# Softmax maxima carried by GpSimd copies instead of matmuls, and a context split in three parts placed by round

## The edit

The maxima of a round are copied by GpSimd, quarter by quarter, side by side into 32 partitions, reduced there by VectorE, and copied back to the four quarters by GpSimd. TensorE and ScalarE have no part in it. The context is loaded and split in three column parts (768, 384 and 450 columns). GpSimd's casts and subtractions stand in its program behind the maxima of named rounds; so do its pieces of the next block.

```diff
-COLS = [(0, 384), (384, 384), (768, 418), (1186, 416)]
-HALVES = [(0, 768), (768, S)]
+COLS = [(0, 384), (384, 384), (768, 384), (1152, 450)]
+THIRDS = [(0, 768), (768, 1152), (1152, SP)]
...
-EVENTS = {... 7: [("v", 2), ("k", 1, 0), ("k", 1, 1)],
-          8: [("k", 1, 2), ("k", 1, 3)], ...}
+EVENTS = {... 7: [("v", 2), ("k", 1, 0)],
+          8: [("k", 1, 1), ("k", 1, 2), ("k", 1, 3)], ...}
-HIGH_AT = 4
+HIGH_AT = {3: 1, 4: 2}
+FIRST_SPLITS = {3: ["high0", "high1", "low0"], 4: ["low1", "low2"], 5: ["low3", "low4", "low5"]}
+SPLITS = {1: ["high0", "high1"], 2: ["low0"], 3: ["low1"], 4: ["low2", "low3"], 5: ["low4", "low5"]}
+ZERO_AT, ROOT_AT, TWICE_AT = (3, 1), (5, 0), (6, 1)
...
         load_bias(4)
         load_context(1, 0)
         load_bias(5)
+        load_context(1, 1)
+        load_context(1, 2)
         load_bias(6)
         load_bias(7)
-        load_context(1, 1)
...
-        for b in range(1, B):
-            for i in range(KC):
+        def move_tops(R):
+            pool.wait_ge(s_read, NR * (R + 1))
+            if R >= 2:
+                pool.wait_ge(neg_ready, R - 1)
+            for a in range(QS_PARTS):
+                if a:
+                    pool.wait_ge(tops_moved, QS_PARTS * R + a)
+                nc.gpsimd.tensor_copy(by_quarter[R % 2][:, a, :], top[R % 2][a * QR:(a + 1) * QR, :]).then_inc(tops_moved, 1)
+
+        def spread_tops(R):
+            pool.wait_ge(neg_ready, R + 1)
+            pool.wait_ge(tops_moved, QS_PARTS * (R + 1))
+            if R >= 2:
+                pool.wait_ge(exp_done, NR * (R - 1))
+            for a in range(QS_PARTS):
+                if a:
+                    pool.wait_ge(neg_spread, QS_PARTS * R + a)
+                nc.gpsimd.tensor_copy(neg_max[R % 2][a * QR:(a + 1) * QR, :], neg_row[R % 2][:, :]).then_inc(neg_spread, 1)
+
+        def split_context(b, what):
+            i = int(what[-1])
+            if what[:-1] == "high":
                 context_high(b, i)
-            for i in range(2 * KC):
+                pool.wait_ge(c_high[i // KC], KC * b + i % KC + 1)
+            else:
                 context_low(b, i)
+                pool.wait_ge(c_ready, NTHIRD * KC * b + i + 1)
+
+        for R in range(NROUND):
+            b, s = divmod(R, ROUNDS)
+            splits = {} if b == B - 1 else SPLITS if b else FIRST_SPLITS
+            if b == B - 1:
+                meanwhile(pool, s, 0)
+            move_tops(R)
+            spread_tops(R)
+            pool.wait_ge(neg_spread, QS_PARTS * (R + 1))
+            for what in splits.get(s, []):
+                split_context(b + 1, what)
+            if b == B - 1:
+                meanwhile(pool, s, 1)
...
         def project(b, event):
-            pe.wait_ge(c_ready, 2 * KC * b + KC * (half_of(event) + 1))
+            pe.wait_ge(c_ready, NTHIRD * KC * b + KC * (thirds_of(event)[-1] + 1))
...
         def step(R):
             n, g = divmod(R, GROUPS)
-            turn_tops(R)
             if R + 1 < NROUND:
                 score(R + 1)
-            spread_tops(R)
...
-        def keep_spread(R):
-            act.wait_ge(neg_spread, R + 1)
-            nc.scalar.copy(neg_max[R % 2][:, :], small_bank[:, spread_at[R % 2]]).then_inc(neg_kept, 1)
-            act.wait_ge(neg_kept, R + 1)
+        def wait_largest(R):
+            act.wait_ge(neg_spread, QS_PARTS * (R + 1))
...
         def largest(R):
-            dve.wait_ge(tops_turned, R + 1)
+            dve.wait_ge(tops_moved, QS_PARTS * (R + 1))
             if R >= 2:
-                dve.wait_ge(neg_spread, R - 1)
-            nc.vector.tensor_reduce(neg_row[R % 2][0:NR, :], small_bank[0:NR, tops_at].rearrange("p (a q) -> p q a", a=QS_PARTS),
+                dve.wait_ge(neg_spread, QS_PARTS * (R - 1))
+            nc.vector.tensor_reduce(neg_row[R % 2][:, :], by_quarter[R % 2][:, :, :].rearrange("q a r -> q r a"),
                                     AX.X, ALU.max, negate=True).then_inc(neg_ready, 1)
```

More of the change, by code:

```diff
@@ L34 @@
 SP = S + 1
-COLS = [(0, 384), (384, 384), (768, 418), (1186, 416)]
-HALVES = [(0, 768), (768, S)]
+COLS = [(0, 384), (384, 384), (768, 384), (1152, 450)]
+THIRDS = [(0, 768), (768, 1152), (1152, SP)]
+NTHIRD = len(THIRDS)
 NCOL = len(COLS)
@@ L42 @@
 SUM_TILES = (range(0, 7), range(7, ST))
-PARTS = [(k, slice(*of)) for of in ((0, HALVES[1][0]), (HALVES[1][0], SP)) for k in range(KC)]
+PARTS = [(k, slice(*of)) for of in THIRDS for k in range(KC)]
 FIRST_EVENTS = {0: [("k", 1, 0), ("k", 1, 1), ("v", 0)], 1: [("v", 1), ("v", 2), ("k", 1, 2)], 2: [("k", 1, 3), ("v", 3), ("v", 4)],
                 3: [("v", 5), ("v", 6)]}
-EVENTS = {4: [("k", 0, 0), ("k", 0, 1), ("v", 0)], 5: [("v", 1)], 6: [("k", 0, 2), ("k", 0, 3)], 7: [("v", 2), ("k", 1, 0), ("k", 1, 1)],
-          8: [("k", 1, 2), ("k", 1, 3)], 9: [("v", 3)], 10: [("v", 4)], 11: [("v", 5), ("v", 6)]}
+EVENTS = {4: [("k", 0, 0), ("k", 0, 1), ("v", 0)], 5: [("v", 1)], 6: [("k", 0, 2), ("k", 0, 3)], 7: [("v", 2), ("k", 1, 0)],
+          8: [("k", 1, 1), ("k", 1, 2), ("k", 1, 3)], 9: [("v", 3)], 10: [("v", 4)], 11: [("v", 5), ("v", 6)]}
 LAST_EVENTS = {4: [("k", 0, 0), ("k", 0, 1), ("v", 0)], 5: [("v", 1), ("v", 2)], 6: [("k", 0, 2), ("k", 0, 3)],
                7: [("k", 1, 0), ("k", 1, 1), ("k", 1, 2)], 8: [("k", 1, 3), ("v", 3), ("v", 4)], 9: [("v", 5)], 10: [("v", 6)]}
-HIGH_AT = 4
+HIGH_AT = {3: 1, 4: 2}
+FIRST_SPLITS = {3: ["high0", "high1", "low0"], 4: ["low1", "low2"], 5: ["low3", "low4", "low5"]}
+SPLITS = {1: ["high0", "high1"], 2: ["low0"], 3: ["low1"], 4: ["low2", "low3"], 5: ["low4", "low5"]}
 EVENTS_OF_BATCH = KC * NCOL + TB
@@ L113, in in_order, with thirds_of @@
     return [("k", 0, j) for j in range(NCOL)] * (b == 0) + sum((FIRST_EVENTS if b == 0 else events).values(), [])
-def half_of(event):
-    return int(event[2] >= NCOL // 2 if event[0] == "k" else PARTS[0][1].stop < min(2 * event[1] + 2, ST) * P)
+def thirds_of(event):
+    at, end = (COLS[event[2]][0], sum(COLS[event[2]])) if event[0] == "k" else (2 * event[1] * P, min((2 * event[1] + 2) * P, SP))
+    return [i for i, (first, stop) in enumerate(THIRDS) if at < stop and first < end]
 def rows_of(t):
@@ L180, in cross_attention @@
     top = [sb(late, f"top{r}", [P, NR]) for r in range(2)]
-    neg_row = [sb(late, f"neg_row{r}", [P, QR]) for r in range(2)]
+    by_quarter = [sb(late, f"by_quarter{r}", [QR, QS_PARTS, NR]) for r in range(2)]
+    neg_row = [sb(late, f"neg_row{r}", [QR, NR]) for r in range(2)]
     neg_max = [sb(late, f"neg_max{r}", [P, NR]) for r in range(2)]
@@ L189, in cross_attention @@
     score_bank, proj_bank, out_bank, small_bank = bank[0:4], bank[4:6], bank[6], bank[7]
-    folded_at, sums_at, tops_at = slice(P, P + NR * HD), slice(P + NR * HD, P + NR * HD + NR), slice(0, P)
-    spread_at = [slice(P + NR * r, P + NR * (r + 1)) for r in range(2)]
+    folded_at, sums_at = slice(P, P + NR * HD), slice(P + NR * HD, P + NR * HD + NR)
     heads_at = slice(BANK - P, BANK)
@@ L199, in cross_attention @@
     xT_filled, xT_kept, q_filled, q_kept = sem("q_xT_filled"), sem("q_xT_kept"), sem("q_filled"), sem("q_kept")
-    c_loaded, c_high, c_ready = [sem(f"c_loaded{i}") for i in range(2 * KC)], [sem(f"c_high{i}") for i in range(2)], sem("c_ready")
+    c_loaded, c_high, c_ready = [sem(f"c_loaded{i}") for i in range(NTHIRD * KC)], [sem(f"c_high{i}") for i in range(NTHIRD)], sem("c_ready")
     p_filled, p_kept = sem("c_projected"), sem("c_projection_kept")
     s_filled, s_read = sem("s_filled"), sem("s_read")
-    tops_turned, neg_ready, neg_spread, neg_kept = sem("tops_turned"), sem("neg_ready"), sem("neg_spread"), sem("neg_kept")
+    tops_moved, neg_ready, neg_spread = sem("tops_moved"), sem("neg_ready"), sem("neg_spread")
     exp_done, turned = sem("exp_done"), sem("turned")
@@ L216, in bank_of, with last_of_third @@
         return proj_bank[before_projection(b, event) % 2]
-    def last_of_half(b, half):
-        return max(b * EVENTS_OF_BATCH + n + 1 for n, event in enumerate(in_order(b)) if half_of(event) == half)
+    def last_of_third(b, i):
+        return max(b * EVENTS_OF_BATCH + n + 1 for n, event in enumerate(in_order(b)) if i in thirds_of(event))
     def keys_of(n):
@@ L251, in sync, with load_context @@
         chunked = lambda ap: ap.rearrange("(k p) n -> p k n", p=P)
-        def load_context(b, half):
+        def load_context(b, third):
             if b:
-                sp.wait_ge(p_filled, last_of_half(b - 1, half))
-            for i, (k, cols) in list(enumerate(PARTS))[half * KC:(half + 1) * KC]:
+                sp.wait_ge(p_filled, last_of_third(b - 1, third))
+            for i, (k, cols) in list(enumerate(PARTS))[third * KC:(third + 1) * KC]:
                 sp.dma_start(raw_c[:, k, cols], dram["ctxT"][b, k, :, cols]).then_inc(c_loaded[i], 16)
@@ L265, in sync @@
         sp.dma_start(raw_wk[:, :, :], chunked(dram["wk"])).then_inc(wk_loaded, 16)
-        load_context(0, 0)
-        load_context(0, 1)
+        for third in range(NTHIRD):
```

(45 more changed lines are left out.)

## What the kernel has to compute

```python
k = jnp.einsum('bld,dhk->blhk', inputs_kv, wk) + bk
v = jnp.einsum('bld,dhk->blhk', inputs_kv, wv) + bv
q = q / jnp.sqrt(jnp.asarray(HEAD_DIM, dtype=q.dtype))
logits = jnp.einsum('bqhd,bkhd->bhqk', q, k)
logits = logits + bias.astype(logits.dtype)
attn = jax.nn.softmax(logits, axis=-1)
ctx = jnp.einsum('bhqk,bkhd->bqhd', attn, v)
```

## Where the time went without the edit

| what | value |
|---|---|
| median of 3 runs | 357.51 us (356.58 to 357.71) |
| the profiled execution's own time | 358.31 us |
| its span on the slowest core | 356.4 us |
| busy: TensorE, VectorE, ScalarE, GpSimd | 323.2, 259.4, 225.5, 37.6 us |
| 39 to 90 us (51 us): TensorE, VectorE, ScalarE busy | 49.84, 44.64, 41.41 us |
| 142 to 193 us (51 us): the same | 43.96, 41.75, 33.29 us |
| GpSimd cast of 128x768 | 0.83 us |
| from the issue of a part of the context to its landing | 4.9 to 5.0 us |

### One profiled run, no edit

One profiled execution on the slowest core, in us unless ns is written; L12 is line 12 of the kernel. 1 busy time (PEld: TensorE's weight loads), 2 busy tenths in 40 slices (PEclk: granted clock), 3 DMA queues, 4 the chain that ended last, 5 costly groups with the idle time before them and its releaser, 6 DMA issues.

```text
span 356.4 us, 9952 instructions; the slowest of 8 cores (351.8 to 356.4 us)
## 1 busy us (share of the span) xinstructions
PE 323.2 (91%) x4064; PEld 273.9 (77%) x4064; DVE 259.4 (73%) x619; ACT 225.5 (63%) x664; POOL 37.6 (11%) x38
## 2 busy tenths in 40 slices
PE   1659999999999999997598869999999999999997
PEld 0537877776777778784377647888899999999996
DVE  2534888899979998789965556576248879998862
ACT  2525789887978788786553616548444977865460
POOL 1010054050213204000220001000000000000000
PEclk9966999999999999999589969999999999999999
DMA  6991392030302030005616070006037655664000
GB/s 152 313 298 50 84 342 83 4 90 3 99 4 90 2 99 5 2 2 122 247 23 217 2 243 0 0 3 210 28 120 251 189 181 209 235 237 120 0 2 29
DMA packets 21356, 39.08 MB, mean 110 GB/s; under 512 B 2752, under 2 KB 15168, under 8 KB 21184
## 3 DMA queue, kind: packets, MB, share of 16 engines
q1 hardware_dynamic: 20608, 38.19, 33.3%
q10 hardware_dynamic: 704, 0.27, 0.3%
HBM read 38.19 MB, written 0.26 MB: 108 GB/s over the span
## 4 chain that ended last, share of the span: by engine, by line
PE 82%; DVE 8%; issue 3%; DMA 3%; ACT 1%; SPq 1%; POOL 0%; DVEq 0%; ACTq 0%
PE bank L320 20%; PE bank L1332 11%; PE bank L1293 11%; PE bank L388 7%; PE bank L357 6%; PE bank L788 5%; PE bank L853 4%; DMA raw_c<-in_ctxT 3%; DVE probs L557 3%; PE bank L365 2%; PE bank L1275 2%; PE bank L815 2%; DVE PT L572 2%; PE bank L1315 2%; PE bank L370 2%
## 5 line engine op out<-in xcount | busy, mean ns | idle before, releaser
L496 ACT ACTIVATE probs<-probs,neg_max 128x416 f32<-128x416 f32 x128 | 81.0, 634 | 1.0
L557 DVE CUSTOM_DVE_ANT_0 probs<-bank,bias 128x416 f32<-128x416 f32 x128 | 67.8, 585 | 7.0 <-PE bank L357 5.8
L572 DVE STREAM_TRANSPOSE PT<-probs 128x832 f32<-128x832 f32 x64 | 66.2, 1034 | 7.5 <-PE bank L388 6.7
L1373 ACT ACTIVATE h_raw<-bank,b 128x256 f32<-128x256 f32 x56 | 25.1, 534 | 14.9 <-PE bank L1293 14.9
L357 PE MATMUL bank<-KT,QM 32*32 32x416 f32 x1024 | 33.5, 555 | 0.8 <-ACT KT L474 0.8
L1192 DVE TENSOR_TENSOR w_low<-raw_w,w_high 128x2048 fp32r<-128x2048 f32 x14 | 32.0, 2287 | 1.0 <-ACT w_high L1349 0.8
L1293 PE MATMUL bank<-allT_high,w_high 128*128 128x256 f32 x112 | 31.6, 282 | 0.0
L1332 PE MATMUL bank<-w_high,hT_high 128*128 128x256 f32 x112 | 31.5, 281 | 0.0
L1332 PE MATMUL bank<-w_high,hT_low 128*128 128x256 f32 x112 | 31.4, 281 | 0.0
L1332 PE MATMUL bank<-w_low,hT_high 128*128 128x256 f32 x112 | 31.4, 281 | 0.0
L1293 PE MATMUL bank<-allT_high,w_low 128*128 128x256 f32 x112 | 31.4, 280 | 0.0
(11 more groups left out here) (148 smaller groups left out, 756.3 us busy)
## 6 DMA issues: line engine op xcount, KB each, us to landing
raw_w<-in_w SPq DMA_DIRECT2D x16, 1024.0 KB, 7.2
bias<-in_bias SPq DMA_DIRECT2D x8, 832.0 KB, 13.8
raw_c<-in_ctxT SPq DMA_DIRECT2D x8, 417.0 KB, 5.0
raw_c<-in_ctxT SPq DMA_DIRECT2D x8, 384.0 KB, 4.9
a_wo<-in_a_wo SPq DMA_DIRECT2D x1, 2048.0 KB, 10.3
a_wq<-in_a_wq SPq DMA_DIRECT2D x1, 1536.0 KB, 12.2
b<-in_b SPq DMA_DIRECT2D x1, 1024.0 KB, 4.7
a_wk<-in_a_wk SPq DMA_DIRECT2D x1, 512.0 KB, 5.3
```

Of the source, the lines that this page charges most:

```text
L496: nc.scalar.activation(probs[R % 2][:, r, :], probs[R % 2][:, r, :], ACT.Exp, bias=neg_max[R % 2][:, r:r + 1], accum_out=total[:, R % TOTA ...
L557: nc.vector.tensor_tensor_reduce(probs[R % 2][:, r, :], score_bank[r][:, 0:ST * QR], bias[:, R % ROUNDS, r, :], 1.0, LOWEST, ALU.add, ALU. ...
L572: nc.vector.transpose(PT[:, slot_of(R) // 2, slot_of(R) % 2, parts, :].rearrange("p r q -> p (r q)"), probs[R % 2][:, parts, :].rearrange( ...
L1373: last = nc.scalar.activation(to[:, half, :], up_bank[q][:, half * TOK:(half + 1) * TOK], ACT.Relu, bias=b1[:, e, 2 * q + half:2 * q + hal ...
```

## Measured

The kernel now needs 1.2% less time.

The changed kernel takes 353.07 us (median of 5 runs, 351.7 to 354.0) against 357.51 us: a ratio of 0.988 with an interval of 0.984 to 0.992, 4.4 us less. Its profiled execution took 352.8 us, with a span of 351.2 us on the slowest core. All ratios are of runs in the faster of the chip's two states; in the slower one the cores of a die show a lower granted clock.

What follows compares the result with a forecast made beforehand. TensorE bounds the overlapping batches, VectorE is next. Rounds 0 to 3 -2 us, round 4 +4, 23 rounds up to 27 -8, last four about nothing: -6 us, 351.5 us, range 345.5 to 358.5, chance 0.68 for faster.

Steps and rivals of the forecast that it cites:

- That TensorE is nearly always busy and its time for the maxima is the gain: While batches overlap: TensorE nearly always busy, 4.83 us per round; of 0.57 us for the maxima, 0.35 to 0.45 can be had.
- Rounds 0 to 3, -2 us: First batch, the rounds before the stall: together 2 us shorter.
- Four GpSimd copies take 0.7 to 1.0 us, and the path from the last maximum to the exponentials 2.1 to 2.4 us: New path of the maxima: copies 0.17 to 0.25 us each, first four hidden; exponentials 2.1 to 2.4 us after last maximum, before 2.01.
- A subtraction of 768 columns fitted in between: GpSimd, later batches: a context subtraction of 768 columns, 1.83 us, fits after the spreading in a round.
- Round 4, +4 us: First batch: projections need the second subtraction, which stands behind round 4's maxima; TensorE waits 3.5 to 4.5 us, summed as +4.
- The 23 rounds up to 27, -0.35 us each, -8 us: Rounds after round 4 up to 27: each 0.35 us shorter from TensorE's freed time, 8 us in all.
- VectorE's full round of 4.38 us: Next limit after TensorE: VectorE works without a gap from 113.38 to 117.76; a smaller reduction may save 0.1 us.
- has about that slack: ScalarE can absorb exponentials starting 2.1 to 2.4 us after the last maximum, against 2.01 us before.
- The last four rounds about nothing: Rounds after 27: about no change in time.
- its estimate of 0.17 to 0.25 us for a copy: GpSimd copies of the maxima: from a tiny operation's 0.10 us plus the semaphore between copies, 0.17 to 0.25 us each.

## Looking back

### Why the prediction was nearly right in the time and wrong in its largest term

The main cause of the outcome, a gain of 4.4 us (ratio 0.988): TensorE, which limited these rounds, no longer spends time on the maxima, 0.57 us per round on its chain of waits (its busy time fell by 15.8 us, 0.49 us per round). With GpSimd moving the maxima but unused matmuls of the same shapes put back, the kernel took 1.0091 of the time before; with the maxima wholly back on TensorE and the rest of the change kept, 1.0088. So moving the maxima is worth about 2%, and the rest of the change costs 0.9%.

Below, "score 6 to 25" is the time from the start of the matmuls of the scores of round 6 to those of round 25, the mean of eight cores; the scores of round n are computed at the start of round n-1. "Eight rounds" are those from score 9 to 17.

- **That TensorE is nearly always busy and its time for the maxima is the gain: right.** The two kernels just named show it.
- **Rounds 0 to 3, -2 us: right.** Score 1 to 5 became 1.7 us shorter.
- **Four GpSimd copies take 0.7 to 1.0 us, and the path from the last maximum to the exponentials 2.1 to 2.4 us: right where GpSimd is free.** Four took 0.9 us, the path 2.29 us. A subtraction of 768 columns fitted in between, as predicted. Two of 450 columns, 2.40 us, which the prediction did not look at, did not: behind them the path was 2.73 us.
- **Round 4, +4 us: the wait was right, and two effects around it were missed.** TensorE waited 3.73 us for the second subtraction of the context and then ran 4.8 us at a granted clock of 0.50; that round grew by 4.7 us. But with the two subtractions left out the kernel won only 2.6 us, since VectorE then waits up to 2.6 us for a bias that the change loads behind more of the context, issued at 45.6 us instead of by 39.0 us.
- **The 23 rounds up to 27, -0.35 us each, -8 us: this is the step that failed.** They brought 4.2 us, 0.18 us each (score 6 to 29 fell from 113.2 to 109.0 us), and the 16 of them from score 9 to 25 only 0.7 us. The size was about right in some of the rounds: the four that begin with scores 10, 11, 12 and 14 became 0.2 to 0.4 us shorter. The two that begin with scores 8 and 9 took 9.63 us together before and after, and those of scores 13 and 15 grew by 0.3 and 0.1 us. The step took VectorE's full round of 4.38 us as the only next limit and held that ScalarE "has about that slack". Two things took the time.
  - The longer path holds up ScalarE, and with it the two PSUM banks of the projections, which ScalarE empties: TensorE waited 2.1 us in eight rounds for ScalarE. With the path cut to one operation those waits were gone, and eight rounds fell from 37.80 to 35.73 us, at most 0.6 us of it from a shorter reduction. That kernel reached 0.9705, but by way of round 4 too, which fell from 10.12 to 6.08 us. Emptying the first of the two banks ahead of the exponentials shortened the rounds with three projections by 1.0 us and lengthened others; that kernel took 0.9914, with an interval that overlaps with that of 0.988.
  - The change moves one projection of keys into the next round, which then has three; the prediction gave that line of the diff no price. With one of them back in its old round, eight rounds fell to 36.95 us, and the kernel reached 0.9834; its interval still overlaps with that of the changed kernel.
- **The last four rounds about nothing: too small.** From score 29 to the end the kernel became 2.1 us shorter. These are rows of the kernel before, VectorE's reduction of the maxima in the last two rounds:

```profile
180.36 0.28 DVE L564 TENSOR_REDUCE neg_row<-bank 4x32 f32<-4x128 f32 x1 [1.31 <-PE bank L365]
...
187.18 0.28 DVE L564 TENSOR_REDUCE neg_row<-bank 4x32 f32<-4x128 f32 x1 [1.15 <-PE bank L365]
```

On this core it waited 1.31 and 1.15 us (on the others 0 to 1.30 us, and 1.15 us on all) for the turning, which stood in TensorE's program behind other matmuls; in the changed kernel the same two reductions wait less than 0.1 us. With the maxima on GpSimd but unused matmuls on TensorE, score 25 to 31 took 29.54 us (before 30.18, after 27.98). So of the 2.2 us that these six rounds won, about 0.6 us came without TensorE's time, from the order, and 1.6 us is TensorE's time.

So the middle was taken 3.8 us too good. Against it stand 2.1 us at the end and 0.5 us up to score 1 that the sum did not have; round 4 cost 0.7 us more and rounds 0 to 3 brought 0.3 us less than forecast. By these means the gain is 3.9 us against the 6 us forecast. That the time is only 1.6 us off is in part luck: errors of opposite sign cancel. What stays open is how the loss in the middle divides between the path and the moved projection: each was undone alone, not both together, and the kernel with the short path still had the moved projection.

### What to carry to other kernels

Work taken off the busiest engine is worth only as much as the engines that free its buffers keep up. Before counting it round by round, ask for each round which buffer is emptied by whom, and what that engine waits for just then. A latency that "fits into the slack" of an in-order engine also delays the engine's other duties, here the emptying of two PSUM banks. And price every moved line of a schedule: one projection moved by one round cost here 2.5 us in the 16 rounds from score 9 to 25 (77.8 against 75.3 us), of which undoing it gave back about 1.6 us in the time of the whole kernel (0.9834 against 0.988).

### What was not expected of the hardware

- A GpSimd copy of 32x4 takes 0.18 us, a dependent one starts 0.24 us after the one before it, and one operation on four times as many partitions, a multiplication of 128x4, took 0.22 us. The Trainium skill, page "GPSIMD Engine Reference", section "2.1 Instruction dispatch", says that each instruction is broadcast to all eight cores and goes through a small dispatcher in software there. The rows fit this: at this size most of the cost is the same for 32 partitions as for 128, while 768 columns take 1.84 us. They do not show the dispatcher itself. A memset of two columns, from which the prediction started, takes 0.10 us; its estimate of 0.17 to 0.25 us for a copy with its wait held the 0.24 us.
- A pause of 3.7 us on TensorE was followed by 4.8 us at half the clock. Work of 4.8 us at 0.50 would be 2.4 us at full clock, so the clock cost about 2.4 us more, an estimate from these rows. In the kernel with the short path the pause at the same place was 1.3 us, and the granted clock behind it stayed at 1.00.
